# Score matmuls in pairs, a new front order, and a last attention begun inside the cross-attention before it

## The edit

The scores of two units (both halves of the heads, on row halves 0 to 63 and 64 to 127 of the array) are issued by one call, `pair_scores`, with their matmuls interleaved, into banks 4 and 5; the call waits until both banks have been read. Matmuls of a block of ones, whose results nobody reads, are issued ahead of the first projection and twice more before the first scores. The first loads are split and reordered: key weights and context ahead of x, value weights after. The order of all lists in 0x and 0a is new (GpSimd's clears ahead of the first norm, the norm of half 0 ahead of that of half 1, first kv_project earlier, and the table HEADS that goes with it). In L1_xattn three turns of queries move ahead of the loop, two more maxima are taken before it, and seven clock-keeping matmuls go. The norm, the turn and two projections of half 0 of 1a are placed in and right after the last steps of L1_xattn, and half 1 follows among the first units. The diff, cut to its core:

```diff
+        ones_w = yT[:, 0, :].bitcast(BF16)
...
-            return min(CH * NH, CH + 3 * (u + 1), 20 + -(-CH * (u + 1) // HS))
-
-        QUERY_TURNS = {(0, s_): (1 + s_ // 2, s_ % 2) for s_ in range(2 * TT - 2)}
+            return min(CH * NH, CH + max(2, 3 * (u + 1)), 20 + -(-CH * (u + 1) // HS))
+
+        EARLY_TURNS = {10: (1, 0, 2), 11: (1, 1, 3), 13: (2, 0, 1)}
+        QUERY_TURNS = {(0, 0): (2, 1), (0, 1): (3, 0), (0, 2): (3, 1)}
...
+            sp.dma_start(wall[:, :, D:2 * D], wall_d[:, :, D:2 * D]).then_inc(wall_k_in, 16)
+            sp.dma_start(srcT[:], a["ctx64T"].rearrange("(c p) n -> p c n", p=P)).then_inc(src_in, 16)
             sp.dma_start(x[:], a["x"].rearrange("(t p) n -> p t n", p=P)).then_inc(x_in, 16)
             sp.dma_start(cf[:], a["cf"]).then_inc(cf_in, 16)
-            sp.dma_start(wall[:, :, D:3 * D], wall_d[:, :, D:3 * D]).then_inc(wall_kv_in, 16)
-            sp.dma_start(srcT[:], a["ctx64T"].rearrange("(c p) n -> p c n", p=P)).then_inc(src_in, 16)
+            sp.dma_start(wall[:, :, 2 * D:3 * D], wall_d[:, :, 2 * D:3 * D]).then_inc(wall_v_in, 16)
...
+            pool.memset(ones_w[:, 0:512], 1.0).then_inc(prep, 1)
             for i in range(3):
                 pool.memset(ctx_ring[i][:, :, S:SP], 0.0).then_inc(prep, 1)
             for i in range(2):
                 pool.memset(Ks[i][:, :, KQ:KQ2], 1.0).then_inc(prep, 1)
-            pool.wait_ge(cf_in, 16)
-            norm_root("0x", 1)
-            norm_root("0x", 0)
             clear_values()
             pool.wait_ge(at["v0"], 2)
             lk(pool.memset(v_ctx[:], 0.0))
             lk(pool.memset(v_ctx[:, :, :, 16:17], 1.0))
             pool.memset(zero_f[:], 0.0).then_inc(m1["zero"], 1)
+            pool.wait_ge(cf_in, 16)
+            norm_root("0x", 0)
+            norm_root("0x", 1)
...
-            for t in range(TT - 1):
-                add_out(t)
+            add_out(0)
+            add_out(1)
+            norm_stats("1a", 0)
+            add_out(2)
+            norm_scale("1a", 0)
             outputs(NH - 1)
-            add_out(TT - 1)
-            norm_stats("1a", 0)
+            k_out("1a", 0)
+            add_out(3)
             norm_stats("1a", 1)
-            norm_scale("1a", 0)
-            norm_scale("1a", 1)
-            k_out("1a", 0)
-            k_out("1a", 1)
             unit_max(16)
             unit_subtract(16)
             unit_max(17)
             unit_subtract(17)
+            norm_scale("1a", 1)
...
-            def unit_scores(g):
-                n, h, t, r = unit(g)
+            def pair_scores(g):
+
+                n, h, t, _ = unit(g)
                 head_done("Q", n, h)
                 head_done("K", n, h)
-                if g >= 2:
-                    pe.wait_ge(at["z"], g - 1)
+                if g:
+                    pe.wait_ge(at["z"], g)
                 masked = CFG[n][0]
                 if masked:
                     if g == 0:
                         pe.wait_ge(cb_in, 16)
-                    pe.matmul(bank(4 + g % 2), ident_b, mask_b, start=True, stop=False, skip_group_check=True)
-                rr = slice(64 * r, 64 * r + 64)
+                    for r in range(2):
+                        pe.matmul(bank(4 + r), ident_b, mask_b, start=True, stop=False, skip_group_check=True)
                 for m in range(C):
                     for b2 in range(2):
-                        q0 = (2 * t + b2) * T
-                        ins = pe.matmul(ps[64 * b2:64 * b2 + 64, 4 + g % 2, m * 256:(m + 1) * 256],
-                                        q_T[rr, m, q0:q0 + T], k_Tm[rr, m, :, q0:q0 + T],
-                                        start=not masked, stop=True, skip_group_check=True)
-                ins.then_inc(at["sc"], 1)
+                        for r in range(2):
+                            q0 = (2 * t + b2) * T
+                            rr = slice(64 * r, 64 * r + 64)
+                            ins = pe.matmul(ps[64 * b2:64 * b2 + 64, 4 + r, m * 256:(m + 1) * 256],
+                                            q_T[rr, m, q0:q0 + T], k_Tm[rr, m, :, q0:q0 + T],
+                                            start=not masked, stop=True, skip_group_check=True)
+                ins.then_inc(at["sc"], 2)
...
+            def raise_clock(n):
+                for _ in range(n):
+                    pe.matmul(bank(7), ones_w[:, 0:P], ones_w[:, 0:512], start=True, stop=True, skip_group_check=True)
+
+            pe.wait_ge(prep, 1)
+            raise_clock(8)
             k_project("0x", 0)
+            v_project("0x", 0)
             norm_turn("0x", 0)
+            raise_clock(3)
             q_project("0x", 0)
+            raise_clock(3)
+            pair_scores(0)
             k_project("0x", 1)
-            unit_scores(0)
+            norm_turn("0x", 1)
+            kv_project(0)
+            unit_turn(0)
+            pair_scores(2)
+            unit_values(0)
+            unit_turn(1)
+            q_project("0x", 1)
+            unit_turn(2)
+            unit_values(1)
...
-            maxima(2 * TT, chunks_by(-1))
+            for n in range(2 * TT, chunks_by(-1)):
+                maxima(n, n + 1)
+                if n + 1 in EARLY_TURNS:
+                    turn_queries(*EARLY_TURNS[n + 1])
             pe.wait_ge(mq["qf"], TT)
-            keep_clock(7, 7)
...
             values(NH * HS - 1)
+            pe.wait_ge(mq["exp"], NH * HS)
+            norm_turn("1a", 0)
             turn_out(NH - 1)
+            keep_clock(2, 1)
+            k_project("1a", 0)
             turn_y(NB - 1)
+            q_project("1a", 0)
             project_out(TT - 1)
-            keep_clock(10, 1)
-            pe.wait_ge(mq["exp"], NH * HS)
             pe.wait_ge(mq["x"], TT)
-            norm_turn("1a", 0)
+            pair_scores(16)
+            v_project("1a", 0)
+            unit_turn(16)
+            pair_scores(18)
             norm_turn("1a", 1)
-            q_project("1a", 0)
-            k_project("1a", 0)
+            unit_turn(17)
+            unit_values(16)
             k_project("1a", 1)
             q_project("1a", 1)
-            unit_scores(16)
-            unit_scores(17)
-            v_project("1a", 0)
-            unit_scores(18)
-            unit_turn(16)
-            unit_scores(19)
-            v_project("1a", 1)
-            unit_turn(17)
-            unit_values(16)
-            unit_scores(20)
             unit_turn(18)
             unit_values(17)
-            unit_scores(21)
+            pair_scores(20)
+            unit_values(18)
             unit_turn(19)
-            unit_values(18)
-            unit_scores(22)
+            v_project("1a", 1)
```

More of the change, by code:

```diff
@@ L227, in build @@
         bcol_in = sem("bcol_in")
-        wall_kv_in = sem("wall_kv_in")
+        wall_k_in = sem("wall_k_in")
+        wall_v_in = sem("wall_v_in")
         wall_qo_in = sem("wall_qo_in")
@@ L252, in build @@
         HEADS = {
[L253 to L256, removed]
+            0: "X1a0 X1a1 Y1a0 Xm10".split(),
+            1: "V0x0 K1a0 K1a1 O1a0 Xm11".split(),
+            2: "K0x0 X0x1 Q0x1 Y0x0 X0a0 L0a0 K0a0 V0a0 K0a1 Y0a0 Y0a1 O0a1 Q1a0 Q1a1 Y1a1".split(),
+            3: "X0x0 Q0x0 K0x1 V0x1 O0x0 Y0x1 O0x1 Q0a0 X0a1 L0a1 Q0a1 V0a1 O0a0 Xm00 Xm01 V1a0 V1a1 O1a1".split(),
         }
@@ L489, in _ @@
             split_keys(2)
+            norm_root("m0", 0)
             split_keys(3)
-            norm_root("m0", 0)
             split_keys(4)
@@ L526, in _ @@
             norm_root("1a", 0)
-            norm_root("1a", 1)
             add_bias("1a", 0)
-            add_bias("1a", 1)
-            add_beta(0)
             pool.wait_ge(mq["x"], TT)
@@ L533, in _ @@
             pool.wait_ge(at["v0"], 4)
+            norm_root("1a", 1)
+            add_beta(0)
             add_beta(1)
+            add_bias("1a", 1)
             norm_root("post", 0)
@@ L630, in y_turned @@
                 ins.then_inc(head_read[b], 1)
+            act.wait_ge(prep, 1)
+            act.activation(exp_warm[:], ones_w[:, 0:1], ACT.Exp)
             act.wait_ge(bcol_in, 16)
             norm_turned("0x", 0)
+            v_out("0x", 0)
             q_out("0x", 0)
-            v_out("0x", 1)
             unit_exp(0)
@@ L638, in _ @@
             unit_exp(1)
-            v_out("0x", 0)
+            kv_projected(0)
             unit_turned(0)
+            unit_turned(1)
             unit_exp(2)
             q_out("0x", 1)
-            unit_turned(1)
+            unit_turned(2)
             unit_exp(3)
-            unit_turned(2)
+            v_out("0x", 1)
+            unit_turned(3)
             unit_exp(4)
-            unit_turned(3)
             unit_exp(5)
-            kv_projected(0)
+            kv_turned(0)
             unit_turned(4)
             unit_exp(6)
+            kv_projected(1)
             y_turned("0x", 0)
@@ L654, in _ @@
             unit_exp(7)
-            kv_turned(0)
+            kv_turned(1)
             unit_turned(6)
-            kv_projected(1)
+            kv_projected(2)
```

(228 more changed lines are left out.)

43 lines of the change are left out of this document (6 added, 37 removed).

## What the kernel has to compute

```python
x = x + L0_xattn(ln(x), ctx, ctx)   # causal mask: only the first 64 context rows count
x = x + L0_attn(ln(x))              # keys and values through a latent of 64
x = x + L0_ffn(ln(x))               # 32 experts, top 4, and a shared one
x = x + L1_xattn(ln(x), ctx)        # one shared key/value head, 1601 context rows
x = x + L1_attn(ln(x))              # causal; inside it a layer norm of ln(x) + out
x = x + L1_ffn(ln(x))               # 8 experts, top 1
# every attention, per head:
attn = softmax(q @ k.T / 4 + mask);  out = attn @ v
```

## The kernel as it stood

| | |
|---|---|
| time, median of three runs | 552.4 us (551.25 to 553.91) |
| the profiled execution | 552.53 us, span 550.6 us, granted TensorE clock 0.996 |
| TensorE matmul busy | 519.7 us (94%) |
| TensorE weight load busy | 363.7 us (66%) |
| VectorE busy | 325.7 us (59%) |
| ScalarE busy | 300.3 us (55%) |
| GpSimd busy | 124.2 us (23%) |
| chain that ended last | TensorE 84%, VectorE 8%, GpSimd, DMA, ScalarE and issue 2% each |

### Profiler output for the unedited kernel

The page is one execution under the profiler, slowest core; times in us unless marked ns, Lnnn a source line. Parts: engine busy times, 40 slices in busy tenths (PEclk is TensorE's granted clock), DMA queues, the critical chain, the costliest instruction groups (busy, mean ns, idle before and its releaser), DMA issues.

```text
span 550.6 us, 15198 instructions
## 1 busy us (share of the span) xinstructions
PE 519.7 (94%) x6427; PEld 363.7 (66%) x6427; DVE 325.7 (59%) x672; ACT 300.3 (55%) x511; POOL 124.2 (23%) x217
## 2 busy tenths in 40 slices
PE   3999999889999999889999999999979999999997
PEld 2666567546665666435776767676556657999996
DVE  4455475276666665768999999998146685011011
ACT  0356566676656565358887777877714412432221
POOL 5203602644333333340000000000060043000004
PEclk9999999999999999999999999999999998999999
DMA  8914620805554453820000000000080001798823
GB/s 325 402 45 162 228 92 9 284 8 149 146 158 138 147 155 99 301 83 2 4 3 4 4 2 4 3 4 4 2 307 1 1 2 39 240 353 271 309 90 95
DMA packets 35074, 64.37 MB, mean 117 GB/s; under 512 B 3296, under 2 KB 24800, under 8 KB 34624
## 3 DMA queue, kind: packets, MB, share of 16 engines
q1 hardware_dynamic: 34480, 62.35, 34.3%
q0 software_dynamic: 384, 1.05, 0.6%
q10 hardware_dynamic: 144, 0.01, 0.0%
HBM read 59.40 MB, written 4.00 MB: 115 GB/s over the span
## 4 chain that ended last, share of the span: by engine, by line
PE 84%; DVE 8%; POOL 2%; DMA 2%; ACT 2%; issue 2%; SPq 0%; POOLq 0%; DVEq 0%; ACTq 0%
PE ps L1342 14%; PE ps L1612 10%; PE ps L1743 9%; PE ps L1711 8%; PE ps L1757 7%; PE ps L1626 7%; PE ps L1935 6%; PE ps L1443 4%; PE ps L1317 2%; PE ps L1456 2%; PE ps L1469 2%; PE ps L1423 2%; DVE region L1119 1%; DMA ctx64T<-in_ctx64T 1%; PE ps L1367 1%
## 5 line engine op out<-in xcount | busy, mean ns | idle before, releaser
L1119 DVE TENSOR_REDUCE region<-ps 128x1 f32<-128x512 f32 x192 | 124.1, 687 | 17.9 <-PE ps L1711 17.9
L807 ACT ACTIVATE region<-ps 128x1024 f32<-128x1024 f32 (+1 forms) x112 | 105.9, 963 | 19.7 <-PE ps L1743 19.2
L1711 PE MATMUL ps<-ctx_kT,region 96*32 96x512 bf16 x768 | 82.0, 383 | 2.5 <-DVE region L1119 1.8
L1743 PE MATMUL ps<-region,ctx_kT 98*32 98x512 bf16 x832 | 72.5, 381 | 0.6 <-ACT region L785 0.4
L1757 PE MATMUL ps<-region,ctx_v 128*32 128x128 f32 (+1 forms) x1664 | 70.2, 272 | 0.0
L1612 PE MATMUL ps<-region 128*128 128x512 f16 x264 | 62.9, 379 | 0.3 <-DMA region<-in_moe 0.3
L1757 PEld LDWEIGHTS ps<-region,ctx_v 128*32 128x32 f32 (+1 forms) x1664 | 56.7, 109 | 9.4 <-issue 0.3
L857 ACT ACTIVATE region<-ps,ctx_v 128x128 f32<-128x128 f32 x88 | 25.2, 369 | 60.8 <-PE ps L1342 60.8
L502 POOL TENSOR_TENSOR region<-region 128x512 f32<-128x512 f32 x33 | 38.2, 1157 | 64.7 <-ACT region L734 63.3
L1626 PE MATMUL ps<-region 128*128 128x256 bf16 x384 | 47.2, 273 | 0.9 <-DVE region L1066 0.9
L1626 PEld LDWEIGHTS ps<-region 128*128 128x128 bf16 x384 | 37.4, 98 | 12.3 <-DVE region L1066 1.5
(11 more groups left out here) (230 smaller groups left out, 839.9 us busy)
## 6 DMA issues: line engine op xcount, KB each, us to landing
region<-in_w SPq DMA_DIRECT2D x15, 1024.0 KB, 8.5
region<-in_ctxT SPq DMA_DIRECT2D x8, 1601.0 KB, 7.9
region<-gates SPq DMA_DIRECT2D x30, 256.0 KB, 3.4
ctx_kT<-in_w SPq DMA_DIRECT2D x7, 1024.0 KB, 7.3
region<-in_moe SPq DMA_DIRECT2D x33, 192.0 KB, 2.4
attn_weights<-in_wall SPq DMA_DIRECT2D x1, 2152.0 KB, 21.9
slots_x<-zeros SPq DMA_DIRECT2D x1, 1408.0 KB, 10.5
ctx_v<-in_b2row SPq DMA_DIRECT2D x1, 1024.0 KB, 4.6
```

The lines of the kernel that those rows point to most:

```text
L807: act.activation(probs[u % NP_][:, 0:512 * n_keys], ps[:, pr:pr + n_keys, :].rearrange("p b n -> p (b n)"), ACT.Exp).then_inc(mq["exp"], 1)
L1119: ins = dve.tensor_reduce(mp[g % 2][:, j // 3, j % 3:j % 3 + 1], bank(4 + n % 2), AX.X, ALU.max)
L1711: ins = pe.matmul(ps[32 * i:32 * i + 32, at, :], QT[0:KQ, b, h + i // 2, 32 * (i % 2):32 * (i % 2) + 32], kT[0:KQ, b, 512 * c:512 * c + 51 ...
L1743: ins = pe.matmul(ps[32 * c:32 * c + 32, 2 * (u % 2) + i, :], kT[0:KQ2, b, k * P + 32 * c:k * P + 32 * c + 32], QT[0:KQ2, b, 8 * r:8 * r + ...
```

## Expected

The prediction took TensorE to bound the kernel around the change; start 6, pairing 12 and last attention 6 us sum to 24 us, less 4 for new waits, giving 532 us, range 523 to 542.

## Measured

Run time went down by 4.3%.

The changed kernel takes 528.7 us, median of 4 runs (528.27 to 529.13), against 552.8 us for the kernel before beside it: ratio 0.957, 95% interval 0.954 to 0.959, 24.1 us faster. The forecast was 532 us, range 523 to 542.

What follows compares the result with a forecast made beforehand.

Steps and rivals of the forecast that it cites:

- TensorE bounds the front: From 22 to 45 us TensorE is busy for all 23.00 us, so work taken off it shortens the front directly.
- Pairing: Scores of two units: a pair should cost about what a unit cost, 1.0 us for each of 12 pairs, 12 us.
- Interleaving makes the halves run side by side: Score matmuls use half the array's rows; interleaved with the other half's, they should run side by side.
- Start: First projections: matmuls of ones remove about half of 5.2 us of slowness; with earlier loads and less norm waiting, 6 us.
- Last attention: After the last cross values: one half's norm, turn and two projections move inside the 9.0 us output-projection and norm chain, 6 us.
- Four us taken off for new waits of the pairs: Score pairs: 4 us deducted, as a pair needs both banks subtracted first, ending the alternation of banks.
- called worth little: The turned queries moved ahead were said to be worth little; no size given.
- The way to slower: Row halves do not overlap and every pair waits for VectorE, 33 us against 12 gained: about 573 us; slower 0.03.

## Review

### Why the prediction came out near the time, and which of its steps missed

The change made the kernel 24.1 us faster, 552.8 to 528.7 us. Its main cause is that the scores of two units, on the two row halves of the array, now run beside each other, in an order of calls that fills the wait for each pair. With one matmul on all 128 rows put between the two halves of every pair, and all else as changed, the kernel took 542.6 us, 13.9 us more: 12 us of that is the lost overlap (16 score matmuls in 2.02 us instead of 1.02, twelve times), the rest the added matmuls and the masks taken apart. The begin of the last attention inside the cross-attention is worth 6.4 us (535.1 us with it put back), the order of the first loads 4.0 us (532.7 us with it put back). As each was undone alone, these figures need not add up to the gain.

- **TensorE bounds the front, so freed TensorE time is gained.** Right for the new order: from 22 to 45 us the engine was busy for 23.00 us before and for 22.60 of 23 us after. The pairing by itself does not do it. With the pairs alone, in the old order of calls, the kernel took 555.3 us, 0.8% more than the kernel before (ratio 1.006 to 1.011), although TensorE's busy time fell by 11.8 us: the engine waited for the exponentials and copies of the very pair that it had just scored. Its four runs lay between 552.4 and 557.0 us, the longer three at a lower granted clock (0.986 to 0.991, against 0.994), so a part of the loss goes with the clock; that nothing was gained holds for all four. The new order without the overlap took 0.984 of the time before (0.982 to 0.986), and both together 0.957.
- **Pairing: 12 us, 1.0 us for each of 12 pairs.** Right in kind and nearly in size, with one pair too many: two unmasked units already stood side by side before, 16 matmuls in 1.04 us, so that 11 pairs were to be gained, and pairing alone took 11.8 us off TensorE's busy time. The 13.9 us of the kernel with parted halves is more because it parts that pair too, holds 8 small matmuls that were put in (0.12 us each), and takes the masks apart: a masked pair costs 2.73 us there against 1.63, as two masks together take 0.61 us and two apart 0.71.
- **Interleaving makes the halves run side by side.** The outcome was right, the reason too narrow. With the 8 matmuls of one half issued ahead of the 8 of the other the pair took 1.04 us against 1.02 interleaved, and the kernel 528.4 us. Two unmasked units that stood side by side in the kernel before also took 1.04 us for 16 matmuls. What kept the others apart was what stood between them, a mask or other work on all rows. The Trainium skill, page "TensorEngine Tiling (Array Packing)", section "Key Properties", says that tiles of the array work independently and that a change of the tiling mode drains the engine; the runs agree, with 1.04 us for adjacent halves and 2.34 us (1.01 + 0.32 + 1.01) with a full-array matmul between; a score matmul starts 0.31 us behind a mask, where a mask starts 0.23 us behind another.
- **Start: 6 us, half of it by the matmuls of ones.** The size was right, 6.5 us by the first mask, the matmul that opens the first scores (21.52 to 14.98 us); the cause was wrong. Without the ones the kernel took 529.0 us, no difference that can be measured. They make the first key projection faster (2.40 against 3.75 us), but that time is hidden by the load of the value weights: behind the fast key projection the value projection waits 1.17 us for them and starts at 8.73 us, and without the ones it starts at 8.98. The query projection started at 12.73 us without them and at 12.08 with them. With the loads in the old order, and the ones kept, the first mask came at 19.04 us, behind a key projection of 3.78 us: the order of the loads carries 4.06 of the 6.5 us. The remaining 2.5 us were not isolated by a run, but the chains show where they lie. Before, ScalarE loaded its table of functions between the turn of the norm and its copy, 1.28 us at 12.88 us on the chain; the changed kernel runs one exponential of a single column at the start (a line of the diff that is not in the core shown), and the load lies at 1.19 us, off the chain. And from the start of the query projection to the first mask 2.9 us pass where 6.65 passed: the projection takes 1.98 us instead of 3.75, and the second key projection (3.10 us) stands behind the first scores. Against these 5 us stand the value projection, which now comes ahead of the first scores (2.5 us with the loads in the old order), and a first projection 0.35 us later. The prediction had no term for the table load.
- **Last attention: 6 us.** Right: 6.4 us. From the last cross values to the first mask 12.5 us passed with the begin put back and 6.5 us without (15.9 us in the kernel before, where all four projections stood in that stretch and not two); the 6.0 us arrived at the end in full.
- **Four us taken off for new waits of the pairs.** The sum of the terms without that reduction, 24 us, is what was measured, but not because the terms all came in. Some loss there is: the front gained 6.1 us behind the first mask and the last attention 8.3 us, less than the terms gave them. Gains that were not in the sum made up for it, by luck: 2.2 us between the experts' start and the end of the cross-attention, and 1.4 us ahead of the dispatch to the last experts (1.1 once it is done), where before the granted clock had fallen to 0.79 and 0.64 and 8 clock-keeping matmuls took 3.5 us, after 1.9. In the stretch of the 2.2 us the change turns queries and takes maxima earlier, which had been called worth little, and leaves out seven clock-keeping matmuls that stood on the chain before with 1.62 us; which of these brought it is open. Both gains were read from the two traces and not undone by a run.
- **The way to slower: no overlap, every pair exposed, about 573 us.** Without the overlap the new order still took 542.6 us. The exposed waits were real, but in the order of calls of before: there they ate the whole gain of the overlap.

### What to carry to other kernels

In these runs small matmuls on different row halves overlapped when nothing on all rows stood between them; look for what parts them (a mask, a projection) before rewriting loops. Time freed on one engine is kept only if other work stands ready in that engine's list for the wait that the faster step exposes, so change the order together with the speed, and test each alone to see which of the two is lacking. In the old order each pair stood where its second unit had stood; no other place in that order was tried. Before warming an engine, ask whether the slow work is on the path at all; here loading the first operands earlier was worth 4.0 us and the warming nothing measurable.

### What the runs showed of the hardware

The first matmuls after nothing ran at half speed (0.47 us each, against 0.22 later, as 1.2 GHz is to 2.4), while the granted clock of those windows read 1.00: at the start of the program the durations tell it, the column does not. The 8 ones from 1.3 to 4.9 us were followed at 5.16 us by a projection of 2.40 us; with the loads in the old order 3.6 us without a matmul followed instead, and the projection took 3.78 us, as if nothing had been issued. The Trainium skill, page "TensorE: Matmul & The Clock Gate", section "What's actually happening", puts it that "the default state is throttled, and activity releases the throttle"; these durations agree.

More waits went with a lower clock: with the pairs in the old order the mean granted clock of the execution was 0.994 in the profile and 0.986 to 0.991 in the three other runs, which were 2.7 to 4.6 us longer than the profiled one; the kernel before had 0.991 to 0.997 beside it. From 22 to 45 us, where TensorE was busy for 19.09 us instead of 23.00, it was 0.93 instead of 1.00. That the waits caused it was not tested by a run of its own.
